# Layer-norm passes and a rounding unit on ScalarE, row copies in two parts, late bias rows

### What is the reference?

```python
x = L0_attn_x                                    # (8, 512, 256), one sequence per core, float32
x = x + attn0(layernorm(x), gamma, beta, w_qkv)  # 16 heads of 16, causal, no output weights
x = x + ffn0(layernorm(x), w_gate, w_up, w_down) # 704 hidden; x, h and the weights in blockwise FP4
x = x + attn1(layernorm(x), Wq, bq, Wk, bk, Wv, bv, Wo, bo)   # causal, window of 64
x = x + ffn1(layernorm(x), w_gate, w_up, w_down) # 768 hidden, integer weights / 127

def layernorm(x):
    return (x - mean(x)) / sqrt(var(x) + 1e-5)

def fp4_quant_dequant(x):                        # blocks of 16 along the last dimension
    scale = maximum(max(abs(xb)) / 6.0, 1e-12)
    q = GRID[searchsorted(MID, abs(xb / scale))] * sign(xb / scale) * scale
    # GRID 0, 0.5, 1, 1.5, 2, 3, 4, 6; MID the middles between its values
```

### What does the change do?

ScalarE applies each layer norm as one activation with a scale and a bias; GpSimd makes the bias (minus mean times factor) after the factor. For the weight pieces, ScalarE writes abs(x) times 2^22 - 8, and VectorE rounds with it by the same two passes as before; the quantization of `x` and `h` keeps the exponent bits. Each rows step stands twice in SyncE's list, the first for pass 0, the second for passes 1 and 2. The bias rows have a step of their own on ScalarE's queue, behind the second attention's weight loads. The mask products of a step in the first attention follow all its heads' products, instead of each bank's. The lists of all engines are reordered.

```diff
+ABS_SCALE = 2.0**22 - 8
...
+        def round_by(link, xn, unit_of):
+            v = nc.vector
+            link(v.scalar_tensor_tensor(xn, unit_of, ROUND_C, xn, ALU.max, ALU.add))
+            return v.scalar_tensor_tensor(xn, unit_of, ROUND_C, xn, ALU.max, ALU.subtract)
+
         def quant_round(link, xn):
-            v, exp_b = nc.vector, q_exp[:, 0:xn.shape[-1]]
-            link(v.tensor_scalar(exp_b.bitcast(I32), xn.bitcast(I32), KEEP_BITS, SET_BITS, ALU.bitwise_and,
-                                 ALU.bitwise_or))
-            link(v.scalar_tensor_tensor(xn, exp_b, ROUND_C, xn, ALU.max, ALU.add))
-            return v.scalar_tensor_tensor(xn, exp_b, ROUND_C, xn, ALU.max, ALU.subtract)
+            exp_b = q_exp[:, 0:xn.shape[-1]]
+            link(nc.vector.tensor_scalar(exp_b.bitcast(I32), xn.bitcast(I32), KEEP_BITS, SET_BITS, ALU.bitwise_and,
+                                         ALU.bitwise_or))
+            return round_by(link, xn, exp_b)
...
-                    for n, (of_q, of_k) in enumerate(PASSES):
+                    for n in (1, 2) if step in begun else (0,):
+                        of_q, of_k = PASSES[n]
...
+                    begun.add(step)
...
-                    pool.tensor_tensor(ln_rs[w][:, t:t + 1], ln_ve[w][:, t:t + 1], neg_half[:, :], ALU.pow)\
+                    pc.link(pool.tensor_tensor(ln_rs[w][:, t:t + 1], ln_ve[w][:, t:t + 1], neg_half[:, :], ALU.pow))
+                    pool.tensor_scalar(ln_shift[w][:, t:t + 1], ln_mv[w][:, t, 0:1], ln_rs[w][:, t:t + 1], -1.0, ALU.mult, ALU.mult)\
                         .then_inc(sems["rstdF" if w else "rstd"], 1)
...
-                            if m % per_bank == per_bank - 1:
-                                last = pe.matmul(cols[:, m + 1 - per_bank:m + 1, n - P:n], identb[:, :],
-                                                 repeated(mask_q, per_bank), start=False, stop=True, skip_group_check=True)
...
+                    if a == 0:
+                        for m in range(0, len(heads), per_bank):
+                            last = pe.matmul(cols[:, m:m + per_bank, n - P:n], identb[:, :], repeated(mask_q, per_bank),
+                                             start=False, stop=True, skip_group_check=True)
...
-                    if i == 0:
-                        act.dma_start(biases[:, :], d["biases"]).then_inc(prep_small, 16)
...
+                elif kind == "ln":
+                    t = step[2]
+                    act.wait_ge(*at("rstd", ("ln", i, t, 0)))
+                    act.wait_ge(*at("xT_ps", ("tp", i - 1, t)))
+                    act.activation(xh[:, t, :], xres[half][:, t, :], ACT.Identity, scale=ln_rs[0][:, t:t + 1],
+                                   bias=ln_shift[0][:, t:t + 1]).then_inc(sems["xh_ready"], 1)
...
+                elif kind == "biases":
+                    act.dma_start(biases[:, :], d["biases"]).then_inc(sems["biases_in"], 16)
+                elif kind == "wq":
+                    act.wait_ge(*at("wq2", ("wq", i, 1)))
+                    act.wait_ge(*at("wt_lo", ("wt", i - 2, 1)))
+                    w, tiles = piece(i)
+                    act.activation(wt_raw[i % 2][:, 0:w.shape[-1]], w, ACT.Abs, scale=ABS_SCALE).then_inc(sems["wq_unit"], 1)
...
-            def normalised(w, t, dst, src):
-
-                return dve.tensor_scalar(dst[:, t, :], src[:, t, :], ln_mv[w][:, t, 0:1], ln_rs[w][:, t:t + 1], ALU.subtract,
-                                         ALU.mult)
...
-                    quant_round(ch.link, w).then_inc(sems["wq3"], 1)
+                    round_by(ch.link, w, wt_raw[i % 2][:, 0:w.shape[-1]]).then_inc(sems["wq3"], 1)
```

SyncE's list, before and after:

```diff
-xload.0 wload.0 xload.1 wload.1 rows.0.0 rows.0.1 rows.0.2 rows.0.3 negmax.0.0 negmax.0.1 rows.1.0 rows.1.1
-negmax.0.2 rows.1.2 negmax.0.3 negmax.1.0 negmax.1.1 rows.1.3 negmax.1.2 negmax.1.3 rows.2.0 rows.2.1 negmax.2.0
-rows.2.2 rows.2.3 negmax.2.1 rows.3.0 negmax.2.2 rows.3.1 rows.3.2 negmax.2.3 rows.3.3 negmax.3.0 negmax.3.1
-negmax.3.2 negmax.3.3 store.3 store.4
+xload.0 wload.0 xload.1 wload.1 rows.0.0 rows.0.0 rows.0.1 rows.0.1 rows.0.2 rows.0.2 rows.0.3 rows.0.3 negmax.0.0
+rows.1.0 rows.1.0 negmax.0.1 negmax.0.2 rows.1.1 rows.1.1 rows.1.2 rows.1.2 rows.1.3 negmax.0.3 rows.1.3 negmax.1.0
+negmax.1.1 negmax.1.2 negmax.1.3 rows.2.0 rows.2.0 rows.2.1 rows.2.1 rows.2.2 rows.2.2 rows.2.3 rows.2.3 negmax.2.0
+negmax.2.1 negmax.2.2 rows.3.0 rows.3.0 rows.3.1 rows.3.1 rows.3.2 negmax.2.3 rows.3.2 rows.3.3 rows.3.3 negmax.3.0
+negmax.3.1 negmax.3.2 negmax.3.3 store.3 store.4
```

More of the change, by code:

```diff
@@ L137 @@
[L137 to L146, removed]
@@ L152 @@
[L152 to L156, removed]
+warm.13@0 tp.0.0@5 tp.0.1@3 warm.11@0 qk.0.0@0 qk.0.1@3 v.0@2 warm.5@1 tp.1.0@1 warm.4@4 max.0.0.0@0 max.0.0.1@5
@@ new lines @@
+tp.1.1@7 warm.1@4 wt.0.0@4 warm.3@3 wt.0.1@7 negmax.0.0@6 max.0.1.0@5 max.0.1.1@3 qk.1.0@1 negmax.0.1@7 max.0.2.0@0
+exp.0.0.0@4 max.0.2.1@2 exp.0.0.1@6 pv.0.0.0@5 pv.0.0.1 negmax.0.2@3 max.0.3.0@0 max.0.3.1@1 wt.1.0@4 wt.1.1@0
+qk.1.1@3 out.0.0@2 warm.1@6 negmax.0.3@5 max.1.0.0@0 max.1.0.1@6 exp.0.1.0@4 max.1.0.2@2 exp.0.1.1@1 max.1.0.3@6
+pv.0.1.0@1 pv.0.1.1 exp.0.2.0@4 negmax.1.0@0 max.1.1.0@6 out.0.1@3 warm.1@2 exp.0.2.1@4 max.1.1.1@1 max.1.1.2@6
+max.1.1.3@3 wt.2.0@1 wt.2.1@2 pv.0.2.0@0 pv.0.2.1 exp.0.3.0@6 negmax.1.1@3 max.1.2.0@4 out.0.2@2 max.1.2.1@0
@@ new lines @@
+max.1.2.2@6 exp.0.3.1@5 exp.1.0.0@3 pv.0.3.0@0 pv.0.3.1 max.1.2.3@1 exp.1.0.1@6 out.0.3@0 v.1@5 exp.1.0.2@6
+negmax.1.2@1 max.1.3.0@3 exp.1.0.3@0 max.1.3.1@5 wt.3.0@2 wt.3.1@7 exp.1.1.0@0 max.1.3.2@3 pv.1.0.0@2 pv.1.0.1
+pv.1.0.2 pv.1.0.3 exp.1.1.1@5 out.1.0@0 max.1.3.3@1 exp.1.1.2@3 exp.1.1.3@0 exp.1.2.0@5 pv.1.1.0@7 pv.1.1.1 pv.1.1.2
+pv.1.1.3 negmax.1.3@2 tpF.1.0@0 exp.1.2.1@4 exp.1.2.2@6 warm.2@3 out.1.1@4 wt.4.0@3 u.1.0@0 u.1.1@6 wt.4.1@5
+exp.1.2.3@1 tpF.1.1@0 exp.1.3.0@2 pv.1.2.0@1 pv.1.2.1 pv.1.2.2 pv.1.2.3 exp.1.3.1@4 exp.1.3.2@2 out.1.2@0
@@ new lines @@
+exp.1.3.3@1 u.1.2@4 pv.1.3.0@2 pv.1.3.1 pv.1.3.2 pv.1.3.3 wt.5.0@0 hT.1.0@4 wt.5.1@3 out.1.3@7 u.1.3@5 dn.1.0@2
+warm.8@1 hT.1.1@4 warm.12@1 dn.1.1 hT.1.2@1 warm.5@0 tpF.2.0@3 warm.5@0 u.2.0@3 u.2.1@1 tpF.2.1@5 dn.1.2@0 hT.1.3@3
+u.2.2@4 dn.1.3 tp.2.0@1 u.2.3@6 hT.2.0@4 warm.6@2 tp.2.1@5 warm.5@2 qk.2.0@0 v.2@1 dn.2.0@6 hT.2.1@0 qk.2.1@4 dn.2.1
+hT.2.2@2 max.2.0.0@0 max.2.0.1@4 dn.2.2@3 hT.2.3@6 negmax.2.0@1 max.2.1.0@4 max.2.1.1@1 dn.2.3 tp.3.0@5 negmax.2.1@4
+max.2.2.0@6 max.2.2.1@0 exp.2.0.0@2 exp.2.0.1@6 tp.3.1@4 negmax.2.2@0 max.2.3.0@1 qk.3.0@5 exp.2.1.0@0 exp.2.1.1@2
@@ new lines @@
+max.2.3.1@6 qk.3.1@4 pv.2.0.0@3 pv.2.0.1 exp.2.2.0@6 negmax.2.3@3 out.2.0@0 exp.2.2.1@1 max.3.0.0@3 max.3.0.1@6
+pv.2.1.0@2 pv.2.1.1 exp.2.3.0@0 out.2.1@2 negmax.3.0@3 max.3.1.0@6 max.3.1.1@1 pv.2.2.0@4 pv.2.2.1 exp.2.3.1@5
+negmax.3.1@7 max.3.2.0@3 exp.3.0.0@1 out.2.2@0 max.3.2.1@6 exp.3.0.1@3 pv.2.3.0@2 pv.2.3.1 negmax.3.2@7 max.3.3.0@4
+out.2.3@3 exp.3.1.0@0 v.3@2 tpO.2.0@3 max.3.3.1@0 tpO.2.1@5 pv.3.0.1@7 pv.3.0.2 pv.3.0.3 wo.2.0@3 negmax.3.3@4
+wo.2.1@6 exp.3.1.1@4 out.3.0@3 exp.3.2.0@1 exp.3.2.1@5 pv.3.1.1@0 pv.3.1.2 pv.3.1.3 exp.3.3.0@2 tpF.3.1@7 out.3.1@4
@@ L157 @@
+tpF.3.0@1 exp.3.3.1@5 pv.3.2.1@0 pv.3.2.2 pv.3.2.3 c.3.0@1 out.3.2@4 c.3.1@6 pv.3.3.1@0 pv.3.3.2 pv.3.3.3 c.3.2@7
+out.3.3@5 c.3.3@6 tpO.3.0@0 tpO.3.1@5 dc.3.0@2 dc.3.1 wo.3.0@4 wo.3.1@5 c.3.4@1 c.3.5@3 dc.3.2 dc.3.3 warm.4@7
+tpF.4.0@6 tpF.4.1@7 dc.3.4 dc.3.5 c.4.0@6 c.4.1@5 c.4.2@4 warm.4@0 c.4.3@3 c.4.4@0 dc.4.0@1 c.4.5@4 dc.4.1 dc.4.2
+dc.4.3 warm.2@7 dc.4.4 warm.1@7 dc.4.5
 """,
     "ACT": """
-w0.0 w0.1 tp.0.0 tp.0.1 qk.0.0 qk.0.1 v.0 kpad.1.0 tp.1.0 tp.1.1 wt.0.0 wt.0.1 negmax.0.0 qpad.1.0 bload.0
@@ L170 @@
-c.3.3 tpO.3.0 tpO.3.1 c.3.4 h1.3.3 c.3.5 h1.3.4 h1.3.5 tpF.4.0 tpF.4.1 c.4.0 c.4.1 h1.4.0 c.4.2 h1.4.1 h1.4.2 c.4.3
-c.4.4 h1.4.3 c.4.5 h1.4.4 h1.4.5
+w0.0 ln.0.0.1 ln.0.1.1 w0.1 tp.0.0 tp.0.1 qk.0.0 qk.0.1 wq.0.2 v.0 ln.1.0.1 kpad.1.0 ln.1.1.1 tp.1.0 tp.1.1 wt.0.0
+wq.1.2 negmax.0.0 wt.0.1 qpad.1.0 wload.2 qk.1.0 exp.0.0.0 exp.0.0.1 qpad.1.1 pv.0.0.1 negmax.0.1 negmax.0.2 bload.0
+wt.1.0 wt.1.1 qk.1.1 negmax.0.3 kpad.1.1 exp.0.1.0 exp.0.1.1 wq.2.2 wload.3 bload.1 pv.0.1.1 exp.0.2.0 exp.0.2.1
+bsplit.0 negmax.1.0 wt.2.0 wt.2.1 pv.0.2.1 exp.0.3.0 negmax.1.1 bsplit.1 wq.3.2 exp.0.3.1 wload.4 pv.0.3.1 exp.1.0.0
@@ new lines @@
+exp.1.0.1 v.1 exp.1.0.2 negmax.1.2 exp.1.0.3 wt.3.0 wt.3.1 lnF.1.0.1 exp.1.1.0 pv.1.0.3 wq.4.2 exp.1.1.1 wload.5
+exp.1.1.2 exp.1.1.3 exp.1.2.0 lnF.1.1.1 pv.1.1.3 tpF.1.0 exp.1.2.1 wt.4.0 exp.1.2.2 negmax.1.3 u.1.0 wq.5.2 u.1.1
+exp.1.2.3 wt.4.1 tpF.1.1 exp.1.3.0 pv.1.2.3 exp.1.3.1 exp.1.3.2 biases.0 exp.1.3.3 u.1.2 pv.1.3.3 wt.5.0 hT.1.0
+wt.5.1 u.1.3 lnF.2.0.1 hT.1.1 lnF.2.1.1 hT.1.2 tpF.2.0 u.2.0 u.2.1 tpF.2.1 hT.1.3 u.2.2 ln.2.0.1 tp.2.0 u.2.3
+ln.2.1.1 hT.2.0 tp.2.1 qk.2.0 hT.2.1 qk.2.1 hT.2.2 hT.2.3 negmax.2.0 ln.3.0.1 tp.3.0 negmax.2.1 ln.3.1.1 exp.2.0.0
@@ new lines @@
+tp.3.1 exp.2.0.1 negmax.2.2 qk.3.0 exp.2.1.0 exp.2.1.1 qk.3.1 pv.2.0.1 negmax.2.3 exp.2.2.0 exp.2.2.1 pv.2.1.1
```

(69 more changed lines are left out.)

53 lines of the change are left out of this document (10 added, 43 removed).

### What does the profiler show before the change?

One profiled execution on the slowest core, in us unless ns is written; L12 is line 12 of the kernel. 1 busy time (PEld: TensorE's weight loads), 2 busy tenths in 40 slices (PEclk: granted clock), 3 DMA queues, 4 the chain that ended last, 5 costly groups with the idle time before them and its releaser, 6 DMA issues.

```text
span 208.2 us, 4229 instructions; the slowest of 8 cores (202.5 to 208.2 us)
## 1 busy us (share of the span) xinstructions
PE 182.2 (88%) x1487; PEld 147.7 (71%) x1487; DVE 169.3 (81%) x355; ACT 97.0 (47%) x184; POOL 90.7 (44%) x134
## 2 busy tenths in 40 slices
...
GB/s 162 235 6 144 158 146 181 162 80 50 1 80 70 0 72 0 1 3 259 45 3 0 0 0 30 126 26 128 154 144 159 7 4 1 3 0 3 50 2 50
DMA packets 11860, 14.30 MB, mean 69 GB/s; under 512 B 1280, under 2 KB 10688, under 8 KB 11840
## 3 DMA queue, kind: packets, MB, share of 16 engines
...
## 4 chain that ended last, share of the span: by engine, by line
PE 47%; DVE 35%; issue 8%; DMA 4%; POOL 3%; ACT 0%; POOLq 0%; SPq 0%; DVEq 0%; ACTq 0%
PE ps L973 5%; DVE negm L1244 5%; PE ps L810 4%; DMA rows<-qk 4%; PE ps L881 4%; DVE q_inv L543 3%; PE ps L860 3%; DVE work L1154 3%; DVE work L557 3%; DVE q_neg L544 3%; PE ps L777 3%; PE ps L821 3%; PE ps L741 2%; PE ps L816 2%; PE ps L856 2%
## 5 line engine op out<-in xcount | busy, mean ns | idle before, releaser
L1244 DVE TENSOR_REDUCE negm<-ps 128x4 f32<-128x768 f32 (+4 forms) x40 | 39.4, 1002 | 11.5 <-PE ps L813 6.7
L1064 ACT ACTIVATE work<-ps 128x1024 f32<-128x1024 f32 (+3 forms) x40 | 32.2, 830 | 20.6 <-PE ps L852 10.1
L669 POOL TENSOR_TENSOR ln_rs<-ln_ve,neg_half 128x1 f32<-128x1 f32 x16 | 9.7, 608 | 57.7 <-DVE ln_ve L1150 57.5
L561 POOL TENSOR_TENSOR work<-work,q_scale 128x768 f32<-128x768 f32 (+4 forms) x18 | 17.4, 970 | 31.7 <-DVE work L558 31.5
L810 PE MATMUL ps<-rows 127*128 127x128 f32 (+3 forms) x64 | 19.9, 416 | 3.5 <-DMA rows<-qk 3.5
L741 PE MATMUL ps<-identb 128*128 128x512 bf16 x57 | 19.2, 467 | 2.2 <-POOLq L624 2.2
L848 PE MATMUL ps<-rows 128*128 128x256 f32 (+1 forms) x96 | 18.1, 315 | 2.5 <-DVE work L1294 1.0
L996 ACT ACTIVATE work<-ps 128x256 f32<-128x256 f32 (+2 forms) x30 | 12.9, 430 | 15.9 <-PE ps L881 10.4
L848 PEld LDWEIGHTS ps<-rows 128*128 128x128 f32 x96 | 14.3, 201 | 5.0 <-issue 2.3
L551 POOL TENSOR_TENSOR work<-work,q_inv 128x768 f32<-128x768 f32 (+4 forms) x18 | 17.3, 963 | 0.0
L881 PE MATMUL ps<-work 128*32 128x256 f32 (+3 forms) x352 | 17.2, 321 | 0.0
...
## 6 DMA issues: line engine op xcount, KB each, us to landing
...
```

Of the source, the lines that this page charges most:

```text
L561: return eng.tensor_tensor(blocks(dst), blocks(xn), per_block(q_scale[w], xn.shape[-1] // BLK), ALU.mult)
L1064: act.activation(dst, head_columns(s, n, heads)[:, :, skip:n], ACT.Exp, scale=HD ** -0.5)\
L1244: dve.tensor_reduce(dst, src, AX_X, ALU.max, negate=True).then_inc(sems["max_done"], 1)
```

### How long did it take before?

| what | before |
|---|---|
| median of 3 runs | 210.21 us (208.57 to 211.09) |
| profiled execution's own time | 210.33 us |
| its span, slowest core | 208.2 us (cores 202.5 to 208.2) |
| PE, PEld busy | 182.2 us (88%), 147.7 us (71%) |
| DVE busy | 169.3 us (81%), 355 instructions |
| ACT busy | 97.0 us (47%), 184 instructions |
| POOL busy | 90.7 us (44%), 134 instructions |
| chain that ended last | PE 47%, DVE 35%, issue 8%, DMA 4%, POOL 3%, ACT 0% |

### Did it help?

Faster: a run takes 3.4% less time than it did.

The changed kernel takes 202.73 us (median of 4 runs, 202.29 to 204.27) against 210.4 us before: ratio 0.9661, 95% interval 0.9582 to 0.9741. Spans of the cores run from 196.9 to 200.3 us (median 198.0) where they ran from 202.5 to 208.2 us (median 206.5).

The account below looks back on a forecast made before the run. The prediction took VectorE to bound the kernel from 56 to 128 us, where the change does most. Its terms, 4 + 1.5 - 0.6 + 0.5 - 1, summed to a 4.4 us gain, forecasting 205.8 us, range 201.5 to 210.5.

Parts of the forecast that it names:

- VectorE bounds the middle, and its relief is worth 4 us there: From 56 to 128 us: six normalisations and about four rounding units leave VectorE, some 6 us, of which 4 count as gained.
- Two long normalisations on the chain gain 1.5 us: Two normalisations on the chain of waits, 1.59 and 2.33 us, move to ScalarE and together gain about 1.5 us.
- 0.42 us for ScalarE's pass, 0.6 us for GpSimd's shift: Per normalisation: ScalarE's pass 0.42 us, estimated from 0.84 for a row of 768; GpSimd's second small operation about 0.6.
- The last layer norm loses 0.6 us: Before the final feed-forward part, the last layer norm loses the 0.6 us of GpSimd's second small operation.
- ScalarE's queue costs 1 us: Between the exponentials, ScalarE, 65% busy, takes four rounding units of 0.84 us each; charged as 1 us lost.
- the rival of an in-order queue that holds up what stands behind: ScalarE's steps waiting for GpSimd hold the exponentials, TensorE runs dry, the kernel ends at 213 us; chance of slower 0.15.
- Nothing for the row copies and mask products, half a microsecond for the bias rows: Row copies in two parts and later mask products gain nothing; late bias rows free at most 0.5 us in first slices.

### Why the prediction came out as it did, and where it erred

The main cause is the relief of VectorE: with the normalisations and rounding units put back on it, and all else as changed, the median core took 203.6 us instead of 198.0, against 206.5 before: 5.6 of 8.5 us. The rest is mostly the transfers: with the load of the bias rows, the row copies and the mask products alone put back the median core took 202.2 us. From before to after, each step on the median core of the profiled execution, and on the median over all executions, of the cores whose clock stayed above 0.9:

```
                                     profiled execution      all executions
lists alone                          206.5 -> 208.0  +1.5    205.9 -> 207.2  +1.3
93 instead of 57 filler products     208.0 -> 206.4  -1.6    207.2 -> 205.4  -1.8
bias rows, row copies, mask products 206.4 -> 203.6  -2.8    205.4 -> 203.4  -2.0
both passes off VectorE              203.6 -> 198.0  -5.6    203.4 -> 198.0  -5.4
```

The order matters: with VectorE relieved the transfers and mask products are worth 4.2 us (4.0 over all executions), and the 36 more filler products (TensorE products whose result nothing uses) 0.2 us of time, by the cores up to 1.9.

- **205.8 us, 201.5 to 210.5, 62% faster.** Faster it was, by 7.7 us where 4.4 were forecast.
- **VectorE bounds the middle, and its relief is worth 4 us there.** The mechanism was right and the size near: from the first scores of the second half, near 45 us, to the end the changed kernel takes 153.2 us and with both passes back 157.2, and 3.4 of these 4.0 us stand before the second attention's first scores. The other 1.6 us of the relief stand ahead of 45 us, where I counted nothing and where the cores of one execution scatter by 4 us. The count behind the term was wrong: between 56 and 128 us stand three of the six pieces' units, not four, with 0.43, 0.69 and 0.55 us instead of 0.75 each; that the size came out is in part luck.
- **Two long normalisations on the chain gain 1.5 us.** By its own terms this would be 1.9 us (1.17 and 1.91 less twice 0.6). They vanish, but this is not the offload's doing: with the normalisations back on VectorE in the new lists, they took 446 ns on average against 686 before, and the longest 0.93 us against 2.32, since GpSimd's work no longer stood beside them as it had. That gain belongs to the lists, which by themselves still cost 1.5 us.
- **0.42 us for ScalarE's pass, 0.6 us for GpSimd's shift.** A pass of 256 elements as a third of the 0.84 us for 768 would be 0.28, so the working of 0.42 doesn't hold. ScalarE's took 0.60 and the shift mostly 0.27: one too low, one too high, and the sum was near by luck. The Trainium skill ("ScalarE: Activation LUTs", section "What ACT_TABLE_LOAD costs") gives 186 ns, 0.833 ns per element and 93 ns for each operand read by pointer, an estimate of 585 ns for 256 elements with scale and bias; the trace agrees, with 585 to 602.
- **The last layer norm loses 0.6 us.** It didn't: from the last activation before it to the first after it the median core took 5.27 us, 5.37 before, and 5.7 in the new lists with the normalisations on VectorE.
- **ScalarE's queue costs 1 us.** No run isolates this. On the changed kernel's slowest core ScalarE stood idle 10.5 us for GpSimd's shifts and 1.3 for its divided weights; what of it cost time isn't known. With the same steps squeezed into the lists of before, and 57 filler products, the cores with a clock above 0.9 took 223 to 231 us against 206, and ScalarE's waits for divided weights were 9.3 us: so the rival of an in-order queue that holds up what stands behind is a real danger.
- **Nothing for the row copies and mask products, half a microsecond for the bias rows.** This is the step that failed. The early load of the bias rows alone costs 2.2 us of time (204.93 us): it went out beside the row copies that the second half's scores wait for, which lengthened the copy by 0.2 to 1.3 us, and three more cores of eight lost TensorE's clock there, at 1.7 us on the one that can be compared directly. Row copies and mask products are worth another 1.8 (206.7 us with all three back). 1.2 of them come of one group of row copies in the second attention, where SyncE now sends a negated maximum between the two parts. I reasoned from the 14 groups of 16 in which the two parts stand together, when one of the two others lies on the path.
- **No term for the new lists and the 36 more filler products.** With nothing but the lists changed the kernel took 211.74 us, with the fillers as well 210.05, against 210.3 before: cost and gain cancel, and leaving both out did little harm by luck.

Open: which of the row copies and the mask products gives the other 0.6 us, which is no more than the scatter of the cores; which places in the lists cost their 1.5 us; and why one core keeps its clock after a wait and another doesn't.
